# Vision tower on eight cores: the routing logits as one full product and a stacked high-and-rest product, with one image buffer

## The edit

The logits' features are split 128 and 64 instead of 96 and 96. The first 128 stay one float32 product. The last 64 are stacked twice on 128 partitions: a float32r high part and a rest of the tokens are held on the two halves, and they are multiplied by a float32r high part of the slot vectors (in both halves), then by their rest, in two float32r products. So a group of slots takes one float32 and two float32r products. For that VectorE writes the last 64 features of each token twice, ScalarE makes the high copy with a sign per half, VectorE adds (the new rest2), and once at the start ScalarE and GpSimd split the slot vectors. The layer norm ahead of the logits moves before the second softmax part on VectorE, and the four transposes move between the two halves of the embedding on TensorE. The patches have one buffer, which lies in wbuf0 beside the embedding's weights; an image's patches are fetched once the embedding before it is done, the second image's too. The expert buffers 1 and 2 are filled early instead of 2 and 3.

```diff
-    OWN = 4
+    OWN = 3
...
-        wbuf = [sb("wbuf0", [128, 2 * WIDE]), sb("wbuf1", [128, max(2 * KC * TOK, 2 * WIDE)])]
-        wbuf += [sb(f"wbuf{u}", [128, 2 * WIDE]) for u in range(2, OWN)]
+        wbuf = [sb("wbuf0", [128, max(KC * (TOK + EMB), 2 * WIDE)])]
+        wbuf += [sb(f"wbuf{u}", [128, 2 * WIDE]) for u in range(1, OWN)]
...
         def load_x(eng, i):
 
-            eng.dma_start(xT[i % 2], xT_in[i]).then_inc(x_loaded[i % 2], 16)
+            eng.wait_ge(Z_ready, i)
+            eng.dma_start(xT, xT_in[i]).then_inc(x_loaded, 16)
...
-            sp.dma_start(phiT[:, :, :, :], phiT_in).then_inc(phi_loaded, 16)
+            for c in range(2):
+                sp.dma_start(phi_parts[c], phiT_in[:, c, :, :]).then_inc(phi_loaded, 16)
+            sp.dma_start(wproj[:, :, :], W_proj).then_inc(wproj_loaded, 16)
             load_x(sp, 1)
-            sp.dma_start(wproj[:, :, :], W_proj).then_inc(wproj_loaded, 16)
...
+        def setup_phi_act(act):
+
+            act.wait_ge(phin_ready, 2)
+            act.activation(phi_high[:, :, :], phi_twice, ACT.Copy).then_inc(phi_high_ready, 1)
+
+        def setup_phi_rest(pool):
+
+            pool.wait_ge(phi_high_ready, 1)
+            pool.tensor_tensor(phi_rest[:, :, :], phi_twice, phi_high[:, :, :], ALU.subtract).then_inc(phi_split, 1)
...
+            @staticmethod
+            def turn2(pe, i, bank):
+
+                pe.wait_ge(xn2_ready, i + 1)
+                for t in range(2):
+                    for c in range(2):
+                        src = xn2(i)[:, t, 0:128] if c == 0 else xn2_last[:, t, :, :].rearrange("p u f -> p (u f)")
+                        mm = pe.transpose(ps[:, bank, c * TOK + t * TT:c * TOK + (t + 1) * TT], src, ident[0:TT, 0:TT])
+                mm.then_inc(xn2T_ready, 1)
...
+            @staticmethod
+            def turn2(act, i, bank):
+                if i == 0:
+                    act.wait_ge(half_sign_ready, 1)
+                act.wait_ge(xn2T_ready, i + 1)
+                act.activation(xn2_high[:, :], ps[:, bank, TOK:2 * TOK], ACT.Copy, scale=half_sign[:, 0:1]
+                               ).then_inc(xn2_high_ready, 1)
+                act.activation(xn2T[:, :], ps[:, bank, 0:TOK], ACT.Copy).then_inc(xn2T_copied, 1)
...
                 wait_past(dve, Xs_ready, (i - 1) * 4)
+                wait_past(dve, xn2T_ready, i)
+                for t in range(2):
+                    dve.tensor_scalar(xn2_last[:, t, :, :], h2_all[:, i, t, 128:].unsqueeze(1).broadcast_to([TT, 2, REST]),
+                                      mv2[:, t, 0:1], rs2[:, t:t + 1], ALU.subtract, ALU.mult)
...
+            @staticmethod
+            def rest2(dve, i):
+                wait_past(dve, LT_ready, i * 4)
+                dve.wait_ge(xn2_high_ready, i + 1)
+                dve.wait_ge(xn2T_copied, i + 1)
+                dve.scalar_tensor_tensor(out=xn2_rest[:, :], in0=ps[:, 5, TOK:2 * TOK], scalar=upper[:, 0:1],
+                                         in1=xn2_high[:, :], op0=ALU.mult, op1=ALU.add).then_inc(xn2_split, 1)
+
...
                     pe.wait_ge(xn2T_copied, i + 1)
+                    pe.wait_ge(xn2_split, i + 1)
...
                 for j in (2 * k, 2 * k + 1):
-                    for c in range(2):
-                        mm = pe.matmul(ps[:, logits_bank(i, k), (j % 2) * TOK:(j % 2 + 1) * TOK], phiT[:, c, j, :],
-                                       xn2T[:, c, :], start=(c == 0), stop=(c == 1))
+                    o = ps[:, logits_bank(i, k), (j % 2) * TOK:(j % 2 + 1) * TOK]
+                    pe.matmul(o, phiT[:, j, :], xn2T[:, :], start=True, stop=False)
+                    pe.matmul(o, phi_high[:, j, :], xn2_rest[:, :], start=False, stop=False)
+                    mm = pe.matmul(o, phi_rest[:, j, :], xn2_rest[:, :], start=False, stop=True)
...
-        PE_ORDER = ["a.s0", "a.v", "n.x3", "a.s1", "e.embed0", "e.embed1", "m.turn2", "a.s2", "m.l0", "m.l1", "m.l2",
+        PE_ORDER = ["a.s0", "a.v", "n.x3", "a.s1", "e.embed0", "m.turn2", "e.embed1", "a.s2", "m.l0", "m.l1", "m.l2",
...
-        DVE_ORDER = ["a.s0", "n.x3", "a.s1", "m.norm2", "e.embed", "a.s2", "e.norm1", "m.slot0", "m.slot1", "m.shift1",
+        DVE_ORDER = ["a.s0", "n.x3", "m.norm2", "a.s1", "m.rest2", "e.embed", "a.s2", "e.norm1", "m.slot0", "m.slot1", "m.shift1",
...
-                    if i in range(2, OWN):
+                    if i in range(1, OWN):
                         load_w(sp, i)
...
+                        sp.wait_ge(PT_ready, B * GROUPS)
+                        load_w(sp, OWN + 2)
```

More of the change, by code:

```diff
@@ L127, in vit_tower @@
         mask = sbp(phase_a, "mask", [TT, CAUS])
-        WT = wbuf[0][:, WIDE:WIDE + KC * EMB].rearrange("p (k e) -> p k e", k=KC)
-        wproj = sbp(phase_a, "wproj", [128, GROUPS, EMB])
-        xT = [wbuf[1][:, u * KC * TOK:(u + 1) * KC * TOK].rearrange("p (k t) -> p k t", k=KC) for u in range(2)]
         qT = sbp(phase_a, "qT", [128, GROUPS, TOK], F32R)
@@ L138, in vit_tower @@
         k_rest = sbp(phase_a, "k_rest", [128, GROUPS, TOK], F32R)
+        S = sbp(phase_a, "S", [TT, HEADS, CAUS])
         vaug = sbp(phase_a, "vaug", [TT, 2, HEADS, 2 * HS])
-        S = sbp(phase_a, "S", [TT, HEADS, CAUS])
+        PT = sbp(phase_a, "PT", [TT, 3, HEADS, TT])
+        wproj = sbp(phase_a, "wproj", [128, GROUPS, EMB])
         mn = sbp(phase_a, "mn", [TT, 2, HEADS])
-        PT = sbp(phase_a, "PT", [TT, 3, HEADS, TT])
-        phiT = sbp(phase_a, "phiT", [FC, 2, SJ, 128])
+        phiT = sbp(phase_a, "phiT", [128, SJ, 128])
+        phi_high = sbp(phase_a, "phi_high", [128, SJ, 128], F32R)
+        phi_rest = sbp(phase_a, "phi_rest", [128, SJ, 128], F32R)
+        half_sign = sbp(phase_a, "half_sign", [128, 1])
+        upper = sbp(phase_a, "upper", [128, 1])
         rest_sign = sbp(phase_a, "rest_sign", [128, 1])
-        phisum = sbp(phase_a, "phisum", [FC, 2, NPX])
-        phirs = sbp(phase_a, "phirs", [FC, 2, NPX])
+        phisum = sbp(phase_a, "phisum", [128, 2, NPX])
+        phirs = sbp(phase_a, "phirs", [128, 2, NPX])
         parity = sbp(phase_a, "parity", [128, 1])
@@ L154, in vit_tower @@
         rs1 = sbp(phase_a, "rs1", [TT, 2])
-        turned = [sbp(phase_a, f"turned{part}", [128, 2, blocks, 32]) for part, blocks in enumerate(DEN_BLOCKS)]
-        den, rden = [t_[:, 0, :, :] for t_ in turned], [t_[:, 1, :, :] for t_ in turned]
-        tok_four = turned[0][:, :, :, :].rearrange("p u b c -> p (u b c)")[:, 0:SJ // 2 * TOK].rearrange(
-            "p (j t) -> p j t", j=SJ // 2)
-        rcol = [sbp(phase_a, f"rcol{part}", [128, blocks]) for part, blocks in enumerate(DEN_BLOCKS)]
         onT = sbp(phase_a, "onT", [128, GROUPS, TOK])
@@ L166, in vit_tower @@
         xn2_all = sbp(phase_a, "xn2", [TT, 4, EMB + 1])
+        xn2_last = sbp(phase_a, "xn2_last", [TT, 2, 2, REST])
+        xn2T = sbp(phase_a, "xn2T", [128, TOK])
+        xn2_high = sbp(phase_a, "xn2_high", [128, TOK], F32R)
+        xn2_rest = sbp(phase_a, "xn2_rest", [128, TOK], F32R)
+        slot_max = sbp(phase_a, "slot_max", [128, SJ])
+        E = sbp(phase_a, "E", [128, 2, SLOTS])
+        rz = sbp(phase_a, "rz", [128, SJ])
+        xT = wbuf[0][:, 0:KC * TOK].rearrange("p (k t) -> p k t", k=KC)
+        WT = wbuf[0][:, KC * TOK:KC * (TOK + EMB)].rearrange("p (k e) -> p k e", k=KC)
+        turned = [sbp(phase_a, f"turned{part}", [128, 2, blocks, 32]) for part, blocks in enumerate(DEN_BLOCKS)]
+        den, rden = [t_[:, 0, :, :] for t_ in turned], [t_[:, 1, :, :] for t_ in turned]
+        tok_four = turned[0][:, :, :, :].rearrange("p u b c -> p (u b c)")[:, 0:SJ // 2 * TOK].rearrange(
+            "p (j t) -> p j t", j=SJ // 2)
+        rcol = [sbp(phase_a, f"rcol{part}", [128, blocks]) for part, blocks in enumerate(DEN_BLOCKS)]
         def LT(i):
@@ L177, in xn2 @@
             return xn2_all[:, 2 * (i % 2):2 * (i % 2) + 2, :]
[L179 to L182, removed]
         w_loaded = [sem(f"w_loaded{u}") for u in range(NW)]
-        x_loaded = [sem(f"x_loaded{u}") for u in range(2)]
+        x_loaded = sem("x_loaded")
         first_loaded = [sem(f"first_loaded{c}") for c in range(CHUNKS)]
@@ L207, in vit_tower @@
         phin_ready = sem("phin_ready")
-        phisq = E[0:FC, :, :].rearrange("p c (j q) -> p c j q", j=SJ)
+        phi_high_ready = sem("phi_high_ready")
+        phi_split = sem("phi_split")
+        upper_ready = sem("upper_ready")
+        half_sign_ready = sem("half_sign_ready")
+        phisq = E[:, :, :].rearrange("p c (j q) -> p c j q", j=SJ)
+        phi_twice = Td_all[0][:, :, :].rearrange("p j t -> p (j t)")[:, 0:SLOTS].rearrange("p (j q) -> p j q", j=SJ)
+        phi_parts = (phiT[:, :, :], phi_twice)
         posadd = xn1[:, :, :]
         def load_x(eng, i):
-            eng.dma_start(xT[i % 2], xT_in[i]).then_inc(x_loaded[i % 2], 16)
+            eng.wait_ge(Z_ready, i)
+            eng.dma_start(xT, xT_in[i]).then_inc(x_loaded, 16)
         def load_w(eng, p):
@@ L258, in setup_phi_pool @@
```

(52 more changed lines are left out.)

9 lines of the change are left out of this document (3 added, 6 removed).

## The computation

```python
phi_n = phi * rsqrt(sum(square(phi), axis=0) + 1e-6)      # phi: 64 x 16 x 192
logits = einsum('bmd,npd->bmnp', x, phi_n)                # x: layer-normed tokens, 198 x 192 an image
D = softmax(logits, axis=1)                               # over tokens: dispatch
C = softmax(logits.reshape(b, m, n * p), axis=-1)         # over slots: combine
Xs = einsum('bmd,bmnp->bnpd', x, D)
# per expert: layernorm, w1, gelu, w2 -> Ys
Y = einsum('bsd,bms->bmd', Ys, C)
```

## Where the time went without the edit

| what | value |
|---|---|
| median of 3 runs | 483.19 us |
| profiled execution | 483.05 us, span of the slowest core 481.3 us (cores 476.4 to 481.3) |
| TensorE busy | 458.9 us, 95% of the span |
| VectorE, ScalarE, GpSimd busy | 334.8, 233.4, 92.3 us |
| TensorE in 58 to 254 us | 193.9 of 196 us |
| VectorE in 58 to 254 us | 165.5 of 196 us |
| chain that ended last | TensorE 62%, DMA 14%, VectorE 12%, issue 5%, ScalarE 4% |

### Its profile

How to read it: one execution, slowest core, us unless ns; L and a number is a source line. 1 busy time by engine, 2 the same in 40 slices (tenths; PEclk the granted TensorE clock), 3 DMA queues, 4 the chain that set the end, 5 groups by cost and what they waited for, 6 DMA issues and landing times.

```text
span 481.3 us, 10117 instructions; the slowest of 8 cores (476.4 to 481.3 us)
## 1 busy us (share of the span) xinstructions
PE 458.9 (95%) x3914; PEld 431.7 (90%) x3914; DVE 334.8 (70%) x883; ACT 233.4 (49%) x584; POOL 92.3 (19%) x110
## 2 busy tenths in 40 slices
PE   7899899999999999999998889899999997999997
PEld 7788899989999899899998869799999996999996
DVE  2696979888889798887955588765786656345221
ACT  1355576766847867587694454333433431433000
POOL 1250215104141051231510141401102102000000
PEclk9999999999999999999999999999999998999999
DMA  8610001805405032030198439999999999982011
GB/s 199 188 51 3 1 1 49 231 4 142 143 24 164 1 96 89 18 118 1 50 252 257 147 72 314 310 294 296 285 273 288 282 325 278 245 204 55 25 40 37
DMA packets 20615, 70.43 MB, mean 146 GB/s; under 512 B 2456, under 2 KB 13576, under 8 KB 16376
## 3 DMA queue, kind: packets, MB, share of 16 engines
q1 hardware_dynamic: 19320, 68.57, 50.3%
q10 hardware_dynamic: 1248, 1.22, 1.1%
HBM read 51.08 MB, written 6.08 MB: 119 GB/s over the span
## 4 chain that ended last, share of the span: by engine, by line
PE 62%; DMA 14%; DVE 12%; issue 5%; ACT 4%; POOL 2%; SPq 0%; DVEq 0%; ACTq 0%; POOLq 0%
DMA ein<-ys 12%; PE ps L1413 9%; PE ps L752 8%; PE ps L1319 7%; PE ps L813 7%; PE ps L1287 5%; PE ps L416 4%; PE ps L494 4%; PE ps L530 3%; PE ps L1300 3%; PE ps L787 2%; DMA posb<-in_pos 2%; PE ps L515 2%; PE ps L457 2%; ACT S L571 2%
## 5 line engine op out<-in xcount | busy, mean ns | idle before, releaser
L1331 ACT ACTIVATE hid<-ps,b1T 128x128 f32<-128x128 f32 x192 | 53.1, 375 | 89.4 <-PE ps L1319 47.6
L1319 PE MATMUL ps<-wbuf,hid 128*128 128x192 f32 x384 | 65.4, 327 | 0.8 <-DVE ys L1379 0.8
L571 ACT ACTIVATE S<-S,mn 99x99 f32<-99x99 f32 x192 | 61.8, 409 | 8.8 <-DVE mn L667 8.8
L1319 PEld LDWEIGHTS ps<-wbuf,hid 128*128 128x128 f32 x384 | 62.0, 190 | 1.2 <-issue 1.0
L1287 PE MATMUL ps<-xs,wbuf 128*128 128x128 f32 x384 | 50.6, 282 | 2.1 <-issue 2.1
L1287 PEld LDWEIGHTS ps<-xs,wbuf 128*128 128x128 f32 x384 | 46.5, 194 | 4.7 <-issue 2.6
L1132 POOL TENSOR_TENSOR Td<-LT,tok_bc 128x396 f32<-128x396 f32 x32 | 33.5, 1077 | 89.1 <-ACT tok_bc L833 89.1
L1368 DVE TENSOR_SCALAR xs<-ps,gT,bT 128x128 f32<-128x128 f32 x96 | 32.1, 402 | 25.9 <-PE ps L1269 25.9
L813 PE MATMUL ps<-xn,E 99*128 99x193 f32 x256 | 47.7, 329 | 1.9 <-ACT E L847 1.2
L752 PE MATMUL ps<-xn2T,phiT 96*128 96x198 f32 x256 | 47.0, 334 | 1.3 <-ACT xn2T L538 0.6
L752 PEld LDWEIGHTS ps<-xn2T,phiT 96*128 96x128 f32 x256 | 42.4, 190 | 2.7 <-ACT xn2T L538 2.3
(11 more groups left out here) (127 smaller groups left out, 788.8 us busy)
## 6 DMA issues: line engine op xcount, KB each, us to landing
wbuf<-in_w SPq DMA_DIRECT2D x32, 1152.0 KB, 15.1
ein<-xs SPq DMA_DIRECT2D x32, 192.0 KB, 2.9
combine_scratch<-Td SPq DMA_DIRECT2D x6, 792.0 KB, 5.1
ein<-ys SPq DMA_DIRECT2D x24, 193.0 KB, 15.9
wbuf<-in_xT SPq DMA_DIRECT2D x7, 594.0 KB, 8.9
wbuf<-combine_scratch SPq DMA_DIRECT2D x4, 792.0 KB, 17.9
LT<-combine_scratch SPq DMA_DIRECT2D x2, 792.0 KB, 20.4
cys<-ys SPq DMA_DIRECT2D x8, 193.0 KB, 12.9
```

The lines of the kernel that those rows point to most:

```text
L571: p = act.activation(s, s, ACT.Exp, bias=mn[:, t, n:n + 1], scale=-1.0)
L1319: mm = pe.matmul(ps[:, out_bank(p), u * EMB:(u + 1) * EMB], hid[p % 2][:, u, c, :], ew2[p % NW][:, u, c, :], start=(c == 0), stop=(c == HC ...
L1331: g = act.activation(hid[p % 2][:, u, m, :], ps[:, hidden_bank(p, u), m * 128:(m + 1) * 128], ACT.Gelu, bias=b1T[:, m, 2 * p + u:2 * p + u ...
```

## Forecast, written ahead of the run

The prediction took VectorE's order to gate each attention turn, with TensorE almost never idle. It summed 483.2 - 2.4 (six turns) + 0.7 (start) to some 481.3 us and stated 481.2 us, 8 times in 10 between 477.0 and 485.5.

## Measured

Slower: a run takes 0.52% more time than it did.

The kernel after took 485.87 us (median of 20 runs, 482.02 to 491.99) against 483.0 us before (median of 20 runs). The ratio is 1.0052, 95% interval 1.0031 to 1.0074: slower by half a per cent, about 2.5 us.

What follows compares the result with a forecast made beforehand.

Steps and rivals of the forecast that it cites:

- the last turn: Last turn and image: no gain, as the split lengthens the path as much as the products shorten it.
- TensorE's saving: Attention logits on TensorE: 16 of 32 records become single-pass products, from about 5.8 to 4.3 us, 1.4 us less per image.
- The gain of a turn: Attention turns: VectorE waits less for the last logits despite 0.9 us more work; 0.4 us a turn, 2.4 us for six.
- The late second image: Start: second image lands near 20.5 us, not ready for the embedding at 19.65 us; 0.5 to 1 us lost.
- The strongest way to the other side: VectorE sets the turn's length, 0.2 us more each; late image costs 2 us; 486 us. Slower by over 0.3%: chance 0.20.

## Afterwards

### Why the prediction was wrong

The forecast was 481.2 us, faster by 0.4%, with 477.0 to 485.5 us as its range. The time was 485.87 us and the kernel 0.5% slower. (The forecast's own terms, 483.2 - 2.4 + 0.7, make 481.5 us; 481.3 was written for them.)

**The main cause was not in the sum at all.** The change splits the slot vectors once, in turn 0: a copy on ScalarE, then a subtraction of 128 x 1024 elements on GpSimd. That subtraction (45.17 to 47.97 us on one core) falls on VectorE's subtraction that makes the rest of the keys. The latter took 2.92 us in place of 0.77, and the scores of the next image wait for it. On all cores turn 0 (the first image's attention) became 1.4 to 1.8 us longer (24.8 to 25.2 us against 23.4), with TensorE idle for 1.37 us; 0.3 us of it came back in the next turn. In the next turn TensorE's clock was then granted at 1.2 GHz in place of 2.4 on four of eight cores, for 3.4 or 6.8 us, which cost these another 1.1 or 2.5 us. The spans of these four were 481.8 us in the mean against 477.4 for the other four, and the slowest core sets the time. Two runs show it from both sides. With the copy moved two places ahead in ScalarE's list, so that the subtraction ran at 40.70 us, the key rest took 0.77 us, no core had the low clock in that turn, and the kernel was level with before (482.88 us, ratio 1.0005, 0.9974 to 1.0035; the mean span of a core fell from 479.7 to 477.7 us). With two such instructions put into the kernel before, which nothing read, it became slower by 0.31% (0.03 to 0.58%), with a key rest of 2.75 us and a turn 0 of 24.6 to 24.7 us; there the low clock came on one core of eight. In the profiled executions of all eight kernels it stood in that next turn on 5 of 16 cores with the stall and on none of 48 without it. I had costed the three new steps of every turn, and passed over the one-time setup as if its place in the order were free. The trace of the kernel before held a sign of it: in each of turns 1 to 6 the same subtraction of VectorE took 1.53 us beside a GpSimd addition of 396 columns (1.02 us), against 0.77 us in turn 0. That collision stands in both kernels and was not part of the change. With the split out of the way the kernel was level with before and not 2 us faster, so a second term failed too, that of the last turn below.

The two subtractions did not share anything evenly: VectorE's ended 0.64 us after GpSimd's, not much less than its own 0.77 us. The Trainium skill, on its page "SBUF — State Buffer" in the section "SBUF: two separate sides", says that VectorE and GpSimd have one pair of ports between them under an exclusive lock, which a VectorE operation with two SBUF inputs takes against a GpSimd operation that reads SBUF, and that "the other fully blocks". The trace agrees here: 2.92 us in place of 0.77 beside GpSimd, while shuffles out of PSUM kept their 0.61 us beside the same subtraction. Beside GpSimd operations of three lengths (1.02, 2.63 and 2.80 us) VectorE's ended 0.6 us after GpSimd's each time. It does not agree for every record of GpSimd: beside one with two SBUF inputs of 32 columns, 6.65 us long, at the start of the kernel before, the same subtraction took 0.77 us.

**TensorE's saving: a term mis-sized.** The forecast put the new logits at 1.4 us less per image, from four small products that ran side by side in 0.09 us. The logits of an image went from 5.59 to 4.75 us, so 0.85 us was saved: a float32r product over 128 rows and 198 columns took 0.11 us, and the records that it replaced 0.17 us each and not 0.18.

**The gain of a turn: right in kind, a little small.** Forecast was 0.4 us a turn, with VectorE gating it: 0.9 us of new work there, and a shorter wait for the last logits. Turns 2 to 6 went from 31.31 to 30.79 us, 0.52 each. VectorE's busy time in a turn rose by 0.8 us and its idle time fell by 1.3 us; the wait for the copy of the last logits, 0.77 us, was gone. (At the stated 1.46 ns per column, the 256 columns of the copies and the 198 of the rest product come to 0.66 us; the 0.9 was written without the rest of its working, and turned out near.) TensorE's wait for VectorE's shuffles grew from 0.23 to 0.58 us, which is where part of its 0.85 us went. Turns 2 to 6 won 2.6 us, and turn 1 another 0.5 us once the split was moved (31.5 to 31.0 us).

**The last turn: wrong.** It was forecast that there the shorter products pay for the longer path. With full clock it went from 54.0 to 55.6 us. With the last image's second writing and rest addition left out it took 54.5 us, so 1.1 of the 1.6 us is the serial path of the second writing and the rest, which nothing covers there. The other 0.5 us is not explained. The 1.6 us eat up more than half of what the turns won.

**The late second image: right that it is small.** Forecast was a loss of 0.5 to 1 us at the start. The late fetch alone, put into the kernel before, gave a ratio of 1.0 (0.9966 to 1.0035), which cannot tell a loss of that size from none. Its trace has the first scores 0.2 us later and turn 0 longer by 0.3 us on the six cores whose embedding waited for the image, and the mean span of a core was 0.5 us longer. The strongest way to the other side that was named, 486 us, had the right time and the wrong reason. It had VectorE make each turn 0.2 us longer and the late image cost 2 us; the steady turns became shorter, and for the late image alone the traces show about 0.5 us. That this figure came out near was luck.

**What stays open.** The first scores of the kernel after came 1.3 us later in the mean of eight cores (24.9 against 23.6). Part of that is the scatter from one execution to the next. Over the four kernels that have the change's start as it is (the kernel after, and those with the copy moved, with the subtraction cut to one column, and with the last image's rest left out) the first scores came at 24.6 us in the mean of 32 cores. The kernel before and the one with the two added instructions have one start too, and there it was 24.0 us over 16 cores, 24.3 in the second alone. So some 0.6 of the 1.3 us is borne out, and its cause is open beyond the late image. The low clock near 16 us stood on 7 of those 32 cores and on 1 of those 16. VectorE's first normalisation, slowed to 1.33 us and more beside a GpSimd addition, is not shown to be the reason: with that addition held back behind it the first scores still came at 24.4 us in the mean and as late as 27.4 on one core. It is also open why the same stall brought the low clock on four cores in the kernel after and on one where only the two instructions were added.

### What to carry to other kernels

A one-time setup deserves the same look as the loop: ask which instruction of VectorE runs at the moment a new GpSimd instruction starts, and whether TensorE waits for that one; moving an entry in a list may then be worth more than the loop's whole gain. A saving on the busiest engine is cut to what the next engine in the chain allows, here 0.5 of 0.85 us, and at the last iteration, where nothing overlaps, added serial steps are paid: here 1.1 us. With eight cores and the slowest one counting, compare stretches core by core: on three cores a low clock turned a 1.4 us stall into 4 us. An operation that takes twice as long in one turn as in another, as the keys' rest did in the trace before (1.53 against 0.77 us), tells of a collision, and what a new GpSimd instruction may cost.

### What the runs showed that was not expected

- A subtraction of 594 columns on VectorE took 2.92 us beside a GpSimd subtraction of 1024 columns, 1.53 us beside GpSimd additions of 396 columns and 0.77 us without them; GpSimd's subtraction took 2.80 us there, and 2.37 us at the other place.
- A normalisation with one SBUF input (two instructions of 192 columns) took 1.33 to 1.49 us beside a GpSimd addition of 384 columns, 0.67 us without.
- TensorE was idle for 1.37 us and 0.62 us within 3 us, and the granted clock then fell to 1.2 GHz on some cores and not on others that had the same waits, for 3.4 or 6.8 us.
